# Routing a kernel's last batch before its first expert tiles, with its row scatters in one run

## The chip, the cores and the metric

The kernel runs on one NeuronCore of a Trainium2 chip. The metric is the device time of one execution in microseconds (us), the median of several runs. Engines: PE (TensorE, matmuls; PEld is its weight load, PEldq its sequencer), DVE (VectorE), ACT (ScalarE), POOL (GpSimd), SP (SyncE, whose queue issues most of the DMAs).

## The reference

Input `x` is 16 x 512 tokens of 128 channels. Two blocks are added to it, each normalised:

```python
x = x + _layernorm(attn(_layernorm(x), W_qkv, conv_w, W_z, W_b, W_a, dt_bias, A_log, W_out))
x = x + _layernorm(ffn(_layernorm(x), norm_scale, gate_w, gate_b, mlp1_w, mlp1_b, mlp2_w, mlp2_b))
# attn, per head of 8 (16 heads), a scan over the tokens:
S = S * exp(g_t); S = S + k_t (v_t * b_t)^T; o_t = q_t S
# ffn, on t = rms-normalised tokens:
logits = t @ gate_w + gate_b
top_v, top_i = top_k(logits, 2); probs = softmax(top_v)
y = sum over the 2 chosen experts e of probs * (swiglu(t @ w1[e] + b1[e]) @ w2[e] + b2[e])
```

There are 8 experts, so the 8192 tokens make 16384 rows of expert work.

## The kernel before

**Attention, batch by batch.** One hand-written software pipeline runs over the 16 batches of 512 tokens (0 to 15, `TAIL` = 15): projections and convolution on PE, activations on ACT, eight scans on DVE (line 586), eight products on POOL (`query_product`, L1234), `reduce_v` on PE (L339), then `project_out`, two norms, and `tokens` (ACT L1046), which writes the normalised tokens to `tr`. Every engine has its own instruction list, executed strictly in the order written; engines wait for one another by semaphores (`wait_ge`).

**Routing.** For each batch PE transposes the tokens (`t_transposes`, L363), ACT copies them (`tokens_T`, L1053), PE makes the `logits` (L369). For each pair of batches DVE then takes the two best experts (`take_logits` L637, `choose` L653 to L661, `mark` L664 to L669), ACT makes the shares (`shares`, L1057), PE counts positions (`positions`, L378 to L384), and DVE computes the row in the expert's region (`assign`, L675 to L691), which counts up `s_slot`. POOL's `scatter` (L1242) waits for `s_slot` and sends each batch's tokens to `routed_rows` in DRAM, 8 indirect DMAs a batch, 128 rows each.

**Expert tiles.** 72 tiles (`TILES`) of 256 rows, each of one expert. The row regions and the expert of the first `FULL` = 40 tiles are known before the last four batches are counted; the other 32 tiles come from a second table, and need every scatter landed. In one tile's life:

- SP loads the rows (`load_rows`, L1414) into slot t % 8 of `G`. From tile 8 on it first waits until the results of tile t-8 have landed (`m_out`, L1413). Every 8 tiles it loads 8 row addresses into registers (L1405).
- PE transposes them (L475), ACT and DVE split them in a high and a low half (`thi` L1154, `tlo` L869), PE forms the first product (12 matmuls, L485 to L487), ACT applies the gate (L1162), DVE limits, multiplies and lifts (L863, L877, L885), PE forms the second product (L520, L525), ACT weights it into slot t % 4 of `yw` (L1171, waits for the results of tile t-4 to have landed).
- POOL scatters the two halves to `expert_results` (`send_results`, L1327, two indirect DMAs a tile).

PE's step k runs `transposes(k+1)`, `first_product(k)`, `second_product(k-2)`; before every eighth tile it loads 8 expert numbers into registers (L555), used as addresses of the weights.

**The last batch.** Its transposes and logits are spread over PE's steps 1 and 2, DVE's part over its steps 3, 4 and 6 (L919 to L925), the tables over steps 7 and 8. POOL scatters batch 12 and 13, sends the results of 6 tiles (`EARLY`), scatters batches 14 and 15 (L1344, L1345), and then sends the rest. SP issues 8 writes of padding rows (L1432) between the loads of tile 15 and 16, after waiting for the final counts.

**The end.** After the last tile POOL waits for the last results (L1349), all engines meet at the end of the block, and a final block reads the results back (L1460), adds the two experts' rows (POOL L1490), adds the token's own (PE L1472, then L1477), and normalises (ACT L1497 to L1503, DVE L1511).

## Time and profile before

| | us |
|---|---|
| median of 3 runs (lowest, highest) | 731.11 (729.49, 731.63) |
| the profiled execution: its own time | 731.64 |
| its span in the trace | 729.9 |
| PE busy in the span | 630.4 (86%) |
| DVE, ACT, POOL busy | 550.4, 530.6, 470.8 |
| mean granted clock of PE | 0.941 |

The span is 1.7 us shorter than the execution's time. Times in the trace count from the span's start. Expert tiles run from about 430 us to 685 us. A matmul counts as busy from its start to its modelled end, so shares of a stage say less than the start times of a repeated instruction: the distance between one tile's `thi` (ACT L1154) and the next one's is the time of a tile.

### The profile page before, as it was taken

What the parts mean: (1) busy time and instruction counts of PE and PEld (TensorE: products, weight loads), DVE (VectorE), ACT (ScalarE), POOL (GpSimd) and SP (SyncE); (2) the same over time, 40 slices, a digit from 0 to 9 for tenths busy, and PEclk for the clock granted to TensorE, in tenths of its full rate; (3) what the DMA queues carried; (4) which work ended last, traced back from release to release, by engine and by line L of the source; (5) the groups of instructions that cost most, each with busy time, mean ns of one, the idle gap of its engine ahead of it and who ended that gap; (6) DMA issues with size and microseconds to landing.
All of it is one profiled execution on the core that took longest, in us unless ns stands there. A gap on an engine that the chain in (4) does not pass through costs nothing. (4 is left out here: it accounts for less than half of the span.)

```text
span 729.9 us, 13111 instructions
## 1 busy us (share of the span) xinstructions
PE 630.4 (86%) x3412; PEld 399.8 (55%) x3412; DVE 550.4 (75%) x1182; ACT 530.6 (73%) x1412; POOL 470.8 (65%) x489
## 2 busy tenths in 40 slices
PE   6599999999999999999997677843999999999395
PEld 4244554455455454545453347733888898888132
DVE  6888799878887898889888867832777786778036
ACT  5558899989898998898886347522677776776167
POOL 5053345876977877868678674576566776666491
PEclk9799999999999999999999579886999999999698
DMA  8524762564356435643564231214233332332296
GB/s 275 161 65 112 182 163 63 129 144 106 90 125 160 98 80 141 159 94 92 136 158 102 72 104 52 74 52 132 77 97 99 93 93 78 90 96 58 62 389 244
DMA packets 60402, 87.55 MB, mean 120 GB/s; under 512 B 9946, under 2 KB 30085, under 8 KB 60332
## 3 DMA queue, kind: packets, MB, share of 16 engines
q1 hardware_dynamic: 51100, 69.77, 35.4%
q0 software_dynamic: 8704, 16.93, 8.3%
q8 instruction: 31, 0.51, 0.3%
q14 instruction: 39, 0.32, 0.1%
q10 hardware_dynamic: 528, 0.02, 0.0%
HBM read 25.70 MB, written 24.29 MB: 68 GB/s over the span
## 5 line engine op out<-in xcount | busy, mean ns | idle before, releaser
L1234 POOL TENSOR_TENSOR Sv<-Sv,qs 128x512 f32<-128x512 f32 x128 | 158.5, 1268 | 72.5 <-DVE Sv L586 70.0
L1327 POOL DMA_INDIRECT expert_results<-w x144 | 142.9, 993 | 79.6 <-issue 43.0
L1242 POOL DMA_INDIRECT routed_rows<-tr,slot x128 | 126.3, 987 | 55.2 <-issue 35.9
L586 DVE TENSOR_TENSOR_SCAN Sv<-bank,kv 128x512 f32<-128x512 f32 x128 | 146.0, 1201 | 1.4
L339 PE MATMUL bank<-Sv,red 128*128 128x512 f32 x256 | 131.2, 620 | 9.4 <-POOL Sv L1234 8.8
L1154 ACT ACTIVATE thi<-bank,ns 128x256 f16<-128x256 f32 x72 | 34.2, 475 | 83.6 <-PE bank L475 82.5
L525 PE MATMUL bank<-w,kv 128*128 x576 | 88.7, 291 | 0.0
L485 PE MATMUL bank<-thi,w1hi 128*128 128x256 f16 x288 | 82.4, 286 | 1.8 <-DVE tlo L869 1.8
L869 DVE SCALAR_TENSOR_TENSOR tlo<-bank,ns,thi 128x256 f16<-128x256 f32 x72 | 34.8, 483 | 64.3 <-ACT thi L1154 64.3
L486 PE MATMUL bank<-thi,w1lo 128*128 128x256 f16 x288 | 82.2, 285 | 0.0
L487 PE MATMUL bank<-tlo,w1hi 128*128 128x256 f16 x288 | 82.0, 285 | 0.0
L525 PEld LDWEIGHTS bank<-w,kv 128*128 128x128 f32 x576 | 76.5, 193 | 2.2
L605 DVE TENSOR_TENSOR kv<-kv,bank 128x1024 f32<-128x1024 f32 x64 | 75.2, 1211 | 2.1 <-DMA kv<-vw 2.1
L282 PE MATMUL bank<-xhi,wchi 128*128 128x512 f16 x192 | 74.1, 386 | 2.1 <-DVE xlo L598 2.1
L283 PE MATMUL bank<-xlo,wchi 128*128 128x512 f16 x192 | 73.8, 385 | 0.0
L284 PE MATMUL bank<-xhi,wclo 128*128 128x512 f16 x192 | 73.8, 384 | 0.0
L339 PEld LDWEIGHTS bank<-Sv,red 128*128 128x128 f32 x256 | 45.1, 194 | 50.2 <-POOL Sv L1234 28.5
L885 DVE TENSOR_SCALAR kv<-bank,biasT 128x256 f32<-128x256 f32 x144 | 62.6, 476 | 5.1 <-PE bank L487 5.0
L1162 ACT ACTIVATE kv<-bank,biasT 128x256 f32<-128x256 f32 x144 | 60.7, 482 | 0.0
L475 PE MATMUL bank<-ident,w 128*128 128x128 f32 x144 | 29.6, 289 | 34.0 <-DMA w<-routed_rows 20.9
L877 DVE SCALAR_TENSOR_TENSOR kv<-kv 128x512 f32<-128x512 f32 x72 | 49.1, 682 | 0.1
L1171 ACT ACTIVATE w<-bank,w 128x128 f32<-128x128 f32 x144 | 44.3, 360 | 2.6 <-PE bank L525 2.6
(225 smaller groups left out, 1278.5 us busy)
## 6 DMA issues: line engine op xcount, KB each, us to landing
kv<-vw SPq DMA_DIRECT2D x128, 256.0 KB, 5.8
w<-routed_rows SPq DMA_DIRECT2D x72, 130.0 KB, 2.1
Y<-expert_results SPq DMA_DIRECT2D x16, 512.0 KB, 10.8
tr<-tr SPq DMA_DIRECT2D x16, 256.0 KB, 2.7
out_dram<-X SPq DMA_DIRECT2D x16, 256.0 KB, 3.7
expert_results<-w POOLq DMA_INDIRECT x144, 2.3
routed_rows<-pad SPq DMA_DIRECT2D x16, 130.0 KB, 3.3
w<-in_L_ffn_mlp_w_dram SPq DMA_DIRECT2D x1, 2048.0 KB, 15.9
```

Source lines behind the costliest of these rows:

```text
L282: pe.matmul(to, hi, xh, start=first, stop=False)
L283: pe.matmul(to, hi, xl, start=False, stop=False)
L339: pe.matmul(B_O[:], flat(red[:, v]), Sv[:, v], start=v == 0, stop=v == HD - 1).then_inc(s_red, 1)
L485: pe.matmul(at, w_hi, thi[:, p], start=True, stop=False)
L486: pe.matmul(at, w_lo, thi[:, p], start=False, stop=False)
L487: last = pe.matmul(at, w_hi, tlo[:, p], start=False, stop=True)
L525: last = pe.matmul(at, hid[:, p, c, h * P:(h + 1) * P], w, start=False, stop=c == 1)
L586: dve.tensor_tensor_scan(Sv[:, v], B_D[:], kv[:, v], 0.0, ALU.mult, ALU.add).then_inc(s_scan, 1)
L605: dve.tensor_tensor(two, two, B_K[:].unsqueeze(1).to_broadcast([P, 2, T]), ALU.mult).then_inc(s_kv, 1)
L1234: pool.tensor_tensor(Sv[:, v], Sv[:, v], qs[:, b % 2], ALU.mult).then_inc(s_qS, 1)
L1242: pool.indirect_dma_start(rows, bass.IndirectOffsetOnAxis(ap=slot[:, g % 2, h * C + c, k:k + 1], axis=0), tr[:, r, c, k, :], None).then_in ...
L1327: pool.indirect_dma_start(results, bass.IndirectOffsetOnAxis(ap=G[:, t % DEPTH, h, P + 1:W].bitcast(I32), axis=0), yw[:, t % RING, h], Non ...
```

## The change

- **Last batch first.** On PE, the last batch's transposes and logits stand between the first products of tiles 0 and 1, and its `positions` before tile 2's transposes. On DVE, its `take_logits`, `choose`, `mark` and `assign` stand before the work of step 1; `second_counts` moves from step 7 to 2, `second_table` from 8 to 4. On ACT, `tokens_T` and `shares` stand ahead of the first gate, which takes away two table loads. 
- **Scatters in one run.** POOL scatters batches 12 to 15 and only then sends results. Four of the scatters of batch 12 move in between the products of batch 15.
- **Group 6's positions** (batches 12 and 13) use bank `B_T` in place of `B_W`, so that `project_out(14)` does not wait for DVE's `assign`, which moves behind two scans.
- **One expert number a tile.** PE loads one value ahead of each tile in place of 8 ahead of every eighth.
- **Padding earlier.** SP's padding writes move ahead of the load of tile 8.
- **The end.** The wait for the last results moves from POOL's list, ahead of the meeting of the engines, to SP's list after it.

```diff
                     def project_out(b):
-                        after(pe, s_slot, (b - 1) // 2 if b < TAIL - 1 else NB // 2 - 1)
+                        after(pe, s_slot, (b - 1) // 2)
...
                         if k == TAIL - 1:
-                            positions(NB // 2 - 2, e, B_W)
+                            positions(NB // 2 - 2, e, B_T)
...
-                    for k in range(-1, TILES + 2):
-                        if 0 <= k < TILES and k % GROUP == 0:
-                            pe.wait_ge(m["m_exp"], 1 if k < FULL else 2)
-                            _, values = nc.values_load_multi_w_load_instructions(
-                                tab[0:1, 1, k:k + GROUP], engines=[mybir.EngineType.PE], min_val=0, max_val=E - 1)
...
+                    def load_expert(t):
+                        pe.wait_ge(m["m_exp"], 1 if t < FULL else 2)
+                        _, values = nc.values_load_multi_w_load_instructions(
+                            tab[0:1, 1, t:t + 1], engines=[mybir.EngineType.PE], min_val=0, max_val=E - 1)
+                        experts[t] = values[0]
+
+                    transposes(0)
+                    load_expert(0)
+                    transposes(1)
+                    load_expert(1)
+                    pe.wait_ge(s_w1, E)
+                    pe.wait_ge(s_w1l, E)
+                    first_product(0)
+                    t_transposes(TAIL)
+                    logits(TAIL, B_T)
+                    first_product(1)
+                    positions(NB // 2 - 1, TAIL, B_T)
+                    transposes(2)
+                    load_expert(2)
+                    pe.wait_ge(s_w2, 3)
+                    for k in range(2, TILES + 2):
                         if k + 1 < TILES:
                             transposes(k + 1)
...
+                        second_product(k - 2)
+                        if k + 1 < TILES:
+                            load_expert(k + 1)
...
                     scan(TAIL, 1)
+                    full_tiles()
+                    assign(NB // 2 - 2, B_T)
                     update(TAIL - 1)
...
+                    rows_low(0)
+                    rows_low(1)
                     dve.wait_ge(m["m_bias_s"], 1)
...
+                    lift(0)
+                    take_logits(TAIL, B_T)
+                    choose(NB // 2 - 1)
+                    mark(NB // 2 - 1)
+                    assign(NB // 2 - 1, B_T)
+                    for k in range(1, TILES + 1):
...
                     tokens(TAIL)
+                    tokens_T(TAIL)
+                    shares(NB // 2 - 1)
                     act.preload_act_table_set(GELU_SET)
...
                     query_product(TAIL, 1)
+                    scatter(TAIL - 3, 0, 1)
                     shift(TAIL - 1)
+                    scatter(TAIL - 3, 1, 2)
                     for v in range(2, HD):
                         query_product(TAIL, v)
-                    scatter(TAIL - 3)
+                    scatter(TAIL - 3, 2, C)
                     scatter(TAIL - 2, 0, 2)
                     shift(TAIL)
                     scatter(TAIL - 2, 2, C)
-                    for t in range(EARLY):
-                        send_results(t)
                     scatter(TAIL - 1)
                     scatter(TAIL)
-                    for t in range(EARLY, TILES):
+                    for t in range(TILES):
                         send_results(t)
-                    for q in range(RING):
-                        pool.wait_ge(m_out[q], landed(TILES - RING + q))
...
                 def _(sp):
+                    for q in range(RING):
+                        sp.wait_ge(m_out[q], landed(TILES - RING + q))
                     for b in range(NB):
                         sp.dma_start(Y[:, :, b], rv[:, :, b]).then_inc(o_in[b], 16)
```

How the order changes at three places. POOL from the first two products of batch 15 on, before (L1234 products, L1242 row scatters, L1327 results):

```order
L1234 TENSOR_TENSOR Sv<-Sv,qs 128x512 x2
L1229 TENSOR_TENSOR tb<-NEGM,tsc 128x4
L1234 TENSOR_TENSOR Sv<-Sv,qs 128x512 x6
L1242 DMA routed_rows<-tr,slot 69632x130 x12
L1229 TENSOR_TENSOR tb<-NEGM,tsc 128x4
L1242 DMA routed_rows<-tr,slot 69632x130 x4
L1327 DMA expert_results<-w 16384x128 x12
L1242 DMA routed_rows<-tr,slot 69632x130 x16
L1327 DMA expert_results<-w 16384x128 x132
```

The same place now (L1232, L1240 and L1325 are the same lines):

```order
L1232 TENSOR_TENSOR Sv<-Sv,qs 128x512 x2
L1240 DMA routed_rows<-tr,slot 69632x130 x2
L1227 TENSOR_TENSOR tb<-NEGM,tsc 128x4
L1240 DMA routed_rows<-tr,slot 69632x130 x2
L1232 TENSOR_TENSOR Sv<-Sv,qs 128x512 x6
L1240 DMA routed_rows<-tr,slot 69632x130 x8
L1227 TENSOR_TENSOR tb<-NEGM,tsc 128x4
L1240 DMA routed_rows<-tr,slot 69632x130 x20
L1325 DMA expert_results<-w 16384x128 x144
```

Before, 16 row scatters stand between the results of tiles 5 and 6; now none stands between results, and the first result stands behind all of them.

PE from the transposes of tile 0 on, before (each loaded value has two ISA instructions behind it):

```order
L475 MATMUL bank<-ident,w 128x128 x2
L555 TENSOR_LOAD tab
L555 ISA x16
L475 MATMUL bank<-ident,w 128x128 x2
L485 ISA
```

And now:

```order
L476 MATMUL bank<-ident,w 128x128 x2
L556 TENSOR_LOAD tab
L556 ISA x2
L476 MATMUL bank<-ident,w 128x128 x2
L556 TENSOR_LOAD tab
L556 ISA x2
L486 ISA
```

The load of 8 values, there 9 times in the program, becomes 72 loads of one value.

DVE from the halves of tiles 0 and 1 (`tlo`) on, before (L885 is `lift(0)`, L863 `limit(0)`):

```order
L869 SCALAR_TENSOR_TENSOR tlo<-bank,ns,thi 128x256 x2
L885 TENSOR_SCALAR kv<-bank,biasT 128x256 x2
L863 TENSOR_SCALAR kv<-kv 128x512
L869 SCALAR_TENSOR_TENSOR tlo<-bank,ns,thi 128x256
L877 SCALAR_TENSOR_TENSOR kv<-kv 128x512
```

And now:

```order
L872 SCALAR_TENSOR_TENSOR tlo<-bank,ns,thi 128x256 x2
L888 TENSOR_SCALAR kv<-bank,biasT 128x256 x2
L643 TENSOR_TENSOR lg<-bank,gb 128x32
L659 TENSOR_REDUCE m<-lg 128x8
L660 TENSOR_TENSOR eq<-lg,m 128x64
L661 TENSOR_TENSOR eq<-eq,rank 128x64
L662 TENSOR_REDUCE wm<-eq 128x8
L663 TENSOR_TENSOR one<-rank,wm 128x64
```

The whole routing of the last pair, 27 short instructions, now stands between `lift(0)` and `limit(0)`.

## Rows read from the trace of the kernel before

**Rows 1.** The page: busy us, share of the span and instructions of each engine

```profile
PE 630.4 (86%) x3412; PEld 399.8 (55%) x3412; DVE 550.4 (75%) x1182; ACT 530.6 (73%) x1412; POOL 470.8 (65%) x489
```

**Rows 2.** Windows: stretch, length, busy us of PE, PEld, DVE, ACT, POOL, PEclk, DMA

```profile
480.00:500.00 20.00, 6.48 (x45) 5.12 (x44) 4.05 (x10) 4.19 (x12) 15.43 (x16) 0.66 0.20 63
...
520.00:560.00 40.00, 38.17 (x345) 35.48 (x344) 32.17 (x74) 30.15 (x87) 28.93 (x30) 1.00 0.34 96
```

**Rows 3.** PE's waits from 430 to 690 us: total, times, longest

```profile
PE bank L475 <- DMA w<-routed_rows: 20.9, 3, 13.3
PE bank L475 <- issue: 13.1, 10, 2.7
```

**Rows 4.** ACT's timeline: `thi` of tiles 14, 15, 16, 17, 18 and 71 (the last)

```profile
497.91 0.47 ACT L1154 ACTIVATE thi<-bank,ns 128x256 f16<-128x256 f32 x1 [14.80 <-PE bank L475]
...
501.62 0.48 ACT L1154 ACTIVATE thi<-bank,ns 128x256 f16<-128x256 f32 x1 [1.59 <-PE bank L475]
...
511.60 0.47 ACT L1154 ACTIVATE thi<-bank,ns 128x256 f16<-128x256 f32 x1 [7.87 <-PE bank L475]
...
515.99 0.47 ACT L1154 ACTIVATE thi<-bank,ns 128x256 f16<-128x256 f32 x1 [2.28 <-PE bank L475]
...
518.63 0.47 ACT L1154 ACTIVATE thi<-bank,ns 128x256 f16<-128x256 f32 x1 [0.54 <-PE bank L475]
...
669.50 0.48 ACT L1154 ACTIVATE thi<-bank,ns 128x256 f16<-128x256 f32 x1 [0.92 <-PE bank L475]
```

**Rows 5.** POOL's timeline: end of batch 13, first row of batch 14, results of tile 6

```profile
440.76 1.14 POOL L1242 DMA_INDIRECT routed_rows<-tr,slot  x1 [0.30 <-issue]
...
470.66 0.96 POOL L1242 DMA_INDIRECT routed_rows<-tr,slot  x1 [0.30 <-issue]
...
491.32 1.00 POOL L1327 DMA_INDIRECT expert_results<-w  x1 [0.30 <-issue]
```

**Rows 6.** SP's timeline: the padding writes, between the loads of tiles 15 and 16

```profile
500.87 3.99 SPq L1432 DMA_DIRECT2D routed_rows<-pad  x8
```

**Rows 7.** The steps of the last batch's routing: timelines of ACT, PE and DVE

```profile
436.81 1.65 ACT L1046 ACTIVATE tr<-X,tb,tsc 128x128 f32<-128x128 f32 x4 [0.50 <-POOL tb L1229]
...
415.64 1.06 PE L363 MATMUL bank<-ident,tr 128*128 128x128 f32 x4
...
441.57 0.62 ACT L1053 ACTIVATE tTs<-bank 128x512 f32<-128x512 f32 x1
...
444.06 0.96 PE L369 MATMUL bank<-gw,tTs 128*128 128x8 f32 x8
...
447.62 0.18 DVE L637 TENSOR_TENSOR lg<-bank,gb 128x32 f32<-128x32 f32 x1
...
449.63 0.17 DVE L661 TENSOR_TENSOR pd<-m 128x8 f32<-128x8 f32 x1
...
455.60 0.35 PE L384 MATMUL bank<-mask,ones_b 128*128 128x8 bf16 x8
...
462.45 0.17 DVE L691 CAST slot<-slotf 128x16 int32<-128x16 f32 x1
```

**Rows 8.** One group load of expert numbers on PE's sequencer, 530 to 545 us; the wait

```profile
L555 PEldq FUSED_REGOPS  x8: 146/146/151, 535.4 to 537.4; - x8
L555 PEldq TENSOR_LOAD <-tab x1: 590/590/590, 534.7 to 534.7; - x1
...
537.80 0.41 PE L475 MATMUL bank<-ident,w 128*128 128x128 f32 x2 [0.95 <-issue]
...
L473 PEldq EVENT_SEMAPHORE  x2: 51/51/51, 537.7 to 539.4; - x2
```

**Rows 9.** The end: POOL's last result, its drain, PE's and POOL's first instructions after

```profile
684.07 0.98 POOL L1327 DMA_INDIRECT expert_results<-w  x1 [0.30 <-issue]
...
L278 POOLq DRAIN  x1: 2037/2037/2037, 686.4 to 686.4; - x1
...
688.77 9.95 PE L1472 MATMUL bank<-Sv,ident 128*128 128x512 f32 x16 [12.19 <-PEq L278]
```

More of the change, by code:

```diff
@@ L263, in build_program @@
             PARTS = ((0, FULL), (FULL, TILES))
-            EARLY = 6
             def bank_y(t):
@@ L359, in t_transposes @@
                         pe.wait_ge(s_xlo, min(b + 3, NB))
+                        if b == TAIL - 1:
+                            pe.wait_ge(s_slot, NB // 2 - 1)
                         if b == TAIL:
@@ L551, in _ @@
                     pe.wait_ge(s["bias_row"], 16 * (1 + SPARE))
-                    for k in range(-1, TILES + 2):
-                        if 0 <= k < TILES and k % GROUP == 0:
-                            pe.wait_ge(m["m_exp"], 1 if k < FULL else 2)
-                            _, values = nc.values_load_multi_w_load_instructions(
-                                tab[0:1, 1, k:k + GROUP], engines=[mybir.EngineType.PE], min_val=0, max_val=E - 1)
-                            for i in range(GROUP):
-                                experts[k + i] = values[i]
+                    def load_expert(t):
[3 more added lines that the diff above has]
+                        experts[t] = values[0]
@@ L559, in _ @@
+                    pe.wait_ge(s_w2, 3)
+                    for k in range(2, TILES + 2):
                         if k + 1 < TILES:
                             transposes(k + 1)
-                        if k == 0:
-                            pe.wait_ge(s_w1, E)
-                            pe.wait_ge(s_w1l, E)
-                        if 0 <= k < TILES:
+                        if k < TILES:
                             first_product(k)
-                        if k == 1:
-                            t_transposes(TAIL)
@@ L568, in _ @@
-                        if k == 2:
-                            pe.wait_ge(s_w2, 3)
-                        if k >= 2:
-                            second_product(k - 2)
-                        if k == 2:
-                            logits(TAIL, B_T)
-                        if k == 5:
-                            positions(NB // 2 - 1, TAIL, B_T)
+                        second_product(k - 2)
+                        if k + 1 < TILES:
+                            load_expert(k + 1)
                         if k == 10:
@@ L856, in _ @@
                             gate(k)
-                        if k == TAIL - 1:
-                            full_tiles()
-                            assign(NB // 2 - 2, B_W)
                     def limit(t):
@@ L903, in _ @@
                     update(TAIL)
+                    rows_low(0)
+                    rows_low(1)
                     dve.wait_ge(m["m_bias_s"], 1)
-                    for k in range(-1, TILES + 1):
-                        if k >= 1:
-                            limit(k - 1)
+                    lift(0)
[4 more added lines that the diff above has]
+                    for k in range(1, TILES + 1):
+                        limit(k - 1)
                         if k + 1 < TILES:
                             rows_low(k + 1)
-                        if k >= 1:
-                            hidden(k - 1)
+                        hidden(k - 1)
                         if k == FULL:
                             dve.wait_ge(m["m_bias_s"], 2)
-                        if 0 <= k < TILES:
+                        if k < TILES:
                             lift(k)
-                        if k == 1:
+                        if k == 2:
                             dve.wait_ge(m["m_rs3"], 1)
                             dve.tensor_tensor(shift3[:], NEGM[:], RS3[:], ALU.mult).then_inc(m["m_sh3"], 1)
-                        if k == 3:
-                            take_logits(TAIL, B_T)
-                            choose(NB // 2 - 1)
-                        if k == 4:
-                            mark(NB // 2 - 1)
-                        if k == 6:
-                            assign(NB // 2 - 1, B_T)
-                        if k == 7:
                             dve.wait_ge(s_route, links)
                             second_counts()
-                        if k == 8:
+                        if k == 4:
                             second_table()
@@ L1215, in _ @@
                             gated(k)
-                        if k == 1:
-                            tokens_T(TAIL)
-                        if k == 4:
-                            act.preload_act_table_set(LOG_SET)
-                            shares(NB // 2 - 1)
-                            act.preload_act_table_set(GELU_SET)
                     act.preload_act_table_set(LOG_SET)
@@ L1425, in _ @@
                     copy_rows(TAIL)
-                    for t in range(GROUP, 2 * GROUP):
-                        load_rows(t)
                     sp.wait_ge(m["m_count"], 1)
@@ L1433, in _ @@
                                      pad[:]).then_inc(m["m_pad"], 16)
-                    for t in range(2 * GROUP, FULL):
+                    for t in range(GROUP, FULL):
                         load_rows(t)
```

## The prediction

> **What bounds the kernel now.** The page's first part [rows 1] names PE, busy for 86% of the span. The windows say where it is not: from 480 to 500 us it works for 6.48 of 20 us at a granted clock of 0.66, while POOL is the busiest engine (15.43 us); from 520 us on it is busy nearly always and the clock is 1.00 [rows 2]. The waits [rows 3] give two causes, both in front of a tile's transposes (L475): 20.9 us for the rows of a tile that are not there yet, three times, 13.3 us the longest; and 13.1 us of "issue", ten times, where PE waited for nothing but its own sequencer.
>
> The time of a tile is the distance between two `thi` [rows 4]. Undisturbed it is 518.63 - 515.99 = 2.64 us. Tiles 14 and 16 come after waits of 14.80 and 7.87 us. From tile 16 to tile 71 the 55 steps take 669.50 - 511.60 = 157.90 us, and 55 x 2.64 would be 145.2: the other 12.7 us lie at every eighth tile (tile 17 comes after 4.39 us in place of 2.64), except the third of PE's waits for rows, which I put at 1.0 us (20.9 less 13.3 less about 7).
>
> Why tile 14 is late stands in POOL's list [rows 5]: from 470.66 to 491.32 us it sends the 16 row scatters of batches 14 and 15, 20.66 us, 1.29 each, and the results of tile 6 stand behind them. They start at 491.32, and `thi` of tile 14, whose rows may only be loaded when the results of tile 6 have landed, starts at 497.91: **6.59 us from a first result to the tile eight further on**. Why tile 16 is late stands in SP's list: behind tile 15's load come 8 padding writes from 500.87 to 504.86 [rows 6], with a load of registers on either side.
>
> **The change, part by part.**
>
> *1. When can the scatters start?* They wait for `s_slot` of the last pair. I add up its chain from where ACT is free: `tokens(15)` starts at 436.81 now, 0.50 of it a wait for POOL's `tb`, which stood behind a scatter [rows 7]; now POOL reaches that instruction with nothing to do, so tokens run from 436.3 to 437.95. Then the transposes 1.06 (the price at the lower clock, since PE will have waited for the tokens), `tTs` 0.62, logits 0.96, `take_logits` 0.18; `choose` from 447.62+0.18 to 449.80, 2.0, in eight steps of 0.25; `mark` five such steps, 1.25; positions twice 0.35; the seven steps of `assign` behind the positions 1.75. That is 8.5 us, and with seven handovers between engines at 0.1 (my choice; the gap after `choose` is less) 9.2: **447.2 us**, against 462.62 before [rows 7]. POOL has finished batch 13 at 441.9 [rows 5], as before: the four scatters moved between the products fill time in which POOL waited, and the last products start no later. Nothing is gained by them.
>
> *2. The run and its stall.* 16 scatters, 20.66 us, bring the first result to 468.0. ACT may not write tile 4's results, nor SP load tile 8, before tile 0's results have landed, so PE runs out of work in its seventh step, at about 463 (five tiles at some 3 us from 448), and waits until `thi` of tile 8 at 468.0 + 6.59 = **474.6**. One stall of some 10 us stands where 13.3 and 6.9 were. PE resumes at the lower clock: 501.62 - 497.91 = 3.71 for the next tile [rows 4], so tile 9 at 478.3. From there 2.64 a tile, and 0.3 for `biases(1)` in step 10: tile 16 at 478.3 + 18.5 + 0.3 = 497.1 in place of 511.60. **-14.5 us.**
>
> Step 1 and 2 of DVE, ACT and PE now wait for the routing, with limits, gates and second products of tiles 0 to 3 queued behind it, about 8 us of delay. The cover is POOL's run: tile 3 needs to be weighted by 475, and at 2.9 a tile it is by 462.
>
> *3. One number a tile.* A group load on PE's sequencer starts at 534.7: 0.59 for the load, then 8 values at 0.29 each (535.4 to 537.4 is seven steps), and the array is idle 0.95 [rows 8], about 1.14 with the cold start. So the sequencer was some 1.9 us ahead. A single load costs at most 0.65 + 0.28 = 0.93 of the sequencer (all of the 0.59 fixed), at least 0.4 (an eighth of it). After the group load the sequencer issues a whole tile, from 537.7 to 539.4 [rows 8], in 1.7 us. At most 1.7 + 0.93 = 2.63 of 2.64: it fits, so I take **nothing** for 63 loads in the steady stretch; the cover is the array's own work, and without it the price is 0.93 a tile. Of the 12.7 us at every eighth tile, 1.0 stays: **-11.7 us**.
>
> The Trainium skill ("Runtime: NRT & Kernel Launch", instruction fetch mechanics) says that such a load costs about 200 ns a register, even in bulk. By that a group of eight would take 1.6 us where the trace shows 0.59, and a single one 0.2; the trace decides, and the sum would be the same by both.
>
> *4. Padding.* The final counts now come two of DVE's steps after the slots, at about 452 us. Two register loads on SP, 2.9 each by the parts of PE's [rows 8], and the writes, 4.0 [rows 6], end at about 462, before tile 0's results, sent from 468.0, can have landed: nothing, covered by the stall; without it 4.0 + 2.9.
>
> *5. The end.* POOL's last result is issued at 684.07 to 685.05; it waited for the landing, and drained from 686.4 for 2.04 us before the engines met at 688.7 [rows 9]. Now the drain can begin at 685.1: **-1.3 us**, if it is as long. At least nothing, if the drain is what waits for the landing. SP's wait after the meeting then costs nothing, since the results land by 686.4, and the engines meet at 687.4. PE's block of 16 matmuls (9.95 us) and the loads both start as much earlier.
>
> *6. Taken at nothing:* two table loads fewer on ACT, covered by the stall; project_out(14) earlier, since POOL's products set the end of batch 15, and they start after the same scans.
>
> **Sum**: 731.64 - 14.5 - 11.7 - 1.3 = **704.1 us**. The profiled execution stands 0.5 above the median of the runs, so I say 703.8.
>
> **The rivals.**
>
> *A. POOL becomes the bound.* 144 results at 0.98 + 0.30 [rows 9], with the longer ones among them 1.29, take 186 us; from 468.0 they end at 654.2, while the sum has them at 685.05 - 26.2 = 658.9. POOL is thus 98% busy, and begins behind: tile 5 is weighted after `thi` of tile 9, 478.3, and POOL reaches it at 468.0 + 5 x 2.58 = 480.9, up to 2.6 later. A result must be out 6.59 us before the `thi` of the eighth tile after it, and is ready less than four tiles (10.6) before: 4.0 us of slack at most, so a slow landing may pass on to PE. Against: the backlog melts by 0.05 a tile. If each eighth tile waits 0.8 us: +6.4, **710**. Chance 0.13.
>
> *B. The routing takes longer than its parts*, because DVE and ACT take their first-tile work between: scatters start at 452. +5, **709**. Chance 0.08.
>
> *C. The sequencer just misses*: 1.7 + 0.93 is close to 2.64. At 0.15 a tile, 63 x 0.15: **713**. Chance 0.10.
>
> *D. Slower.* Each single load stops the sequencer where it is no longer ahead, since it also waits each tile for `tlo`, and PE's array stands idle for the load every time: 63 x 0.93 = 58.6, **762**. It decides from 27.5 / 63 = 0.44 us exposed per tile. Against it: 1.9 us of lead at the group load, and the load ran beside matmuls. Chance 0.05.
>
> By the skill's 200 ns a register the exposed load would be 0.2 + 0.28, and this rival would end at 734, about where the kernel is.
>
> *E. The stall only moves*: PE waits at tile 8 as long as it did at tiles 14 and 16, because results and loads of tiles 8 to 15 follow one another at POOL's pace with padding in between; only the group loads and the end are gained: **718**. Chance 0.03.
>
> **How the numbers follow.** The forecast has 0.61. Its own range is 700 to 709: the chain of part 1 has 2 us of doubt on either side, part 5 may give nothing, the wait for rows near the end may go, and a single load may cost a few hundredths. With A and B in full and a part of C the range is 699 to 713, which leaves out D, E and the rest of C. A measurement of this kernel tells about 0.3% from no change, 2 us. Faster 0.93, same 0.02, slower 0.05.
>
> **What the new profile would show.** Right: POOL has 16 scatters in a row from about 447 to 468, then results without a break; one wait of PE of about 10 us before tile 8's transposes, and none at tiles 14 and 16; `thi` every 2.64 us with no longer step at every eighth; last result issued at about 658; engines meet about 2.3 us after it. Wrong: "issue" in front of most transposes (C, D); "DMA w" there again and again (A); the first of the last 16 scatters after 450 (B); a second long stall before tile 17 (E).

## The result and the profile after

The changed kernel takes **714.12 us** (713.55 to 714.34) beside 731.37 us of the kernel before on the same chip: ratio 0.9767, 95% interval 0.9748 to 0.9786, faster by 2.3%. The forecast was 703.8 us, its range 699 to 713. The sign is right, but about 10 us of the forecast gain of 27.5 did not come. The profiled execution took 714.34 us, its span is 712.6 us. Line numbers from here on are those of the changed kernel.

The page of the changed kernel, its first part, answers to [rows 1]; below it two windows, as in [rows 2]:

```profile
PE 629.8 (88%) x3412; PEld 399.2 (56%) x3412; DVE 552.5 (78%) x1182; ACT 528.2 (74%) x1410; POOL 470.9 (66%) x489
```

```profile
480.00:500.00 20.00, 18.81 (x149) 16.12 (x147) 12.65 (x29) 11.20 (x33) 12.62 (x13) 0.95 0.30 82
520.00:560.00 40.00, 39.52 (x358) 36.70 (x356) 32.53 (x75) 31.02 (x90) 29.37 (x31) 1.00 0.37 101
```

From 480 to 500 us PE is now busy for 18.81 us at a granted clock of 0.95, where it was busy for 6.48 us at 0.66. Its waits from 430 to 690 us, as in [rows 3]:

```profile
PE bank L476 <- DMA w<-routed_rows: 12.4, 5, 10.4
PE bank L1468 <- PEq L277: 11.1, 1, 11.1
PE bank L486 <- DVE tlo L872: 3.9, 2, 2.2
PE bank L521 <- ACT w L1173: 1.4, 6, 0.2
PE bank L1468 <- DVE X L1507: 1.2, 1, 1.2
PE bank L364 <- ACT tr L1048: 1.2, 1, 1.2
PE bank L476 <- issue: 1.0, 2, 0.6
```

"issue" fell from 13.1 to 1.0 us, and one stall for rows, 10.4 us, stands for 13.3 and about 7. Two small rows are part of the miss. There are five waits for rows, where the forecast had one; the other four hold 2.0 us. And PE waits six times, 0.2 us each, for ACT's weighting in front of the second product (L521). The kernel before has this wait too, six times, and the forecast had no term for it:

```profile
PE bank L520 <- ACT w L1171: 3.1, 6, 2.0
```

ACT's timeline with `thi` of tiles 7, 8, 9, 10, 16 and 71, as [rows 4]:

```profile
464.30 0.47 ACT L1156 ACTIVATE thi<-bank,ns 128x256 f16<-128x256 f32 x1 [1.05 <-PE bank L476]
...
478.37 0.47 ACT L1156 ACTIVATE thi<-bank,ns 128x256 f16<-128x256 f32 x1 [11.96 <-PE bank L476]
...
482.82 0.47 ACT L1156 ACTIVATE thi<-bank,ns 128x256 f16<-128x256 f32 x1 [2.34 <-PE bank L476]
...
485.98 0.47 ACT L1156 ACTIVATE thi<-bank,ns 128x256 f16<-128x256 f32 x1 [1.05 <-PE bank L476]
...
505.07 0.47 ACT L1156 ACTIVATE thi<-bank,ns 128x256 f16<-128x256 f32 x1 [0.54 <-PE bank L476]
...
654.03 0.48 ACT L1156 ACTIVATE thi<-bank,ns 128x256 f16<-128x256 f32 x1 [0.95 <-PE bank L476]
```

This divides the miss. The span is 17.3 us shorter than before:

| stretch | forecast | measured | missing |
|---|---|---|---|
| to `thi` of tile 8 | 474.6 | 478.37 | 3.8 |
| tile 8 to 16 | 22.5 | 26.70 | 4.2 |
| tile 16 to 71 | 146.2 | 148.96 | 2.8 |
| tile 71 to POOL's last result issued | 15.55 | 14.82 | -0.7 |
| from there to the first read-back | 2.4 | 3.40 | 1.0 |

(15.55 is 685.05 - 669.50 of [rows 4, 9].) Behind the read-back it is 40.35 us in place of 41.15.

**Where the first 3.8 us went.** They begin in the last batch of attention, where the forecast took the products as not moved. DVE's timeline of the kernel before, from batch 14's gate (`gz`) on, and the start of POOL's third product (products and scans are counted from 0, so this is product 2):

```profile
398.86 0.69 DVE L614 TENSOR_TENSOR gz<-bank,zr 128x512 f32<-128x512 f32 x1
399.47 0.41 DVE L754 SCALAR_TENSOR_TENSOR w<-first_row,count 128x256 f32<-128x256 f32 x1
399.80 0.16 DVE L675 TENSOR_SCALAR wa<-p 128x8 f32<-128x8 f32 x1
```

```profile
412.46 7.38 POOL L1234 TENSOR_TENSOR Sv<-Sv,qs 128x512 f32<-128x512 f32 x6 [2.07 <-DVE Sv L586]
```

The same engine in the changed kernel, and then POOL's timeline:

```profile
398.20 0.69 DVE L620 TENSOR_TENSOR gz<-bank,zr 128x512 f32<-128x512 f32 x1
...
400.11 2.34 DVE L592 TENSOR_TENSOR_SCAN Sv<-bank,kv 128x512 f32<-128x512 f32 x2
402.36 2.88 DVE L760 SCALAR_TENSOR_TENSOR w<-first_row,count 128x256 f32<-128x256 f32 x1
405.16 0.16 DVE L681 TENSOR_SCALAR wa<-p 128x8 f32<-128x8 f32 x1
```

```profile
402.46 2.49 POOL L1232 TENSOR_TENSOR Sv<-Sv,qs 128x512 f32<-128x512 f32 x2
408.10 1.01 POOL L1240 DMA_INDIRECT routed_rows<-tr,slot  x1 [3.15 <-DVE slot L697]
409.41 0.96 POOL L1240 DMA_INDIRECT routed_rows<-tr,slot  x1 [0.30 <-issue]
411.18 0.20 POOL L1227 TENSOR_TENSOR tb<-NEGM,tsc 128x4 f32<-128x4 f32 x1 [0.81 <-ACT tsc L1042]
411.89 0.98 POOL L1240 DMA_INDIRECT routed_rows<-tr,slot  x1 [0.51 <-issue]
413.18 0.96 POOL L1240 DMA_INDIRECT routed_rows<-tr,slot  x1 [0.30 <-issue]
414.16 2.48 POOL L1232 TENSOR_TENSOR Sv<-Sv,qs 128x512 f32<-128x512 f32 x2
```

The same DVE operation (`full_tiles`, L760) takes 2.88 in place of 0.41 us: it lies beside POOL's two query products (402.46 to 404.95) and ends at 405.24, 0.3 us behind them. And POOL's product 2 stands behind the shift and four scatters. From the start of `gz` to product 2 it is 15.96 us (398.20, 414.16), where it was 13.60 (398.86, 412.46): 2.4 us more, of which 0.7 do not show in the absolute times, since this gate starts that much earlier. The Trainium skill ("SBUF — State Buffer", section "SBUF: two separate sides") says that DVE and GpSimd share one port pair as an exclusive lock, for a DVE operation with two SBUF inputs or in a two-port mode, and that "the other fully blocks". This trace agrees: L760 has two inputs in SBUF, and it took 2.88 us. The rows do not show which of the two came first, since DVE's starts 0.10 us earlier than POOL's and is the one that waits.

The rest: the last routing's slots are ready at 449.66 and the first of the 16 scatters starts at 449.93, forecast 447.2. The run ends with the first result at 471.70, forecast 468.0: 21.77 us for the 16 in place of 20.66, since four of them last 1.14 to 1.40 us in place of 0.96. From the first result to `thi` of tile 8 it is 6.67 us, forecast 6.59.

### The profile page after: what moved, and what is told of

It reads as the page before. It is cut to its first block and busy times, and to the rows that moved or that the text cites. A ratio compares the mean times of both kernels' runs of the same rounds, so it can differ in the third digit from the quotient of the medians.

```text
span 712.6 us, 13172 instructions
## 1 busy us (share of the span) xinstructions
PE 629.8 (88%) x3412; PEld 399.2 (56%) x3412; DVE 552.5 (78%) x1182; ACT 528.2 (74%) x1410; POOL 470.9 (66%) x489
## 5 line engine op out<-in xcount | busy, mean ns | idle before, releaser
L1232 POOL TENSOR_TENSOR Sv<-Sv,qs 128x512 f32<-128x512 f32 x128 | 158.5, 1272 | 68.1 <-DVE Sv L592 65.8
L1325 POOL DMA_INDIRECT expert_results<-w x144 | 144.0, 1000 | 53.4 <-issue 45.6
L1240 POOL DMA_INDIRECT routed_rows<-tr,slot x128 | 125.5, 981 | 65.3 <-issue 35.3
L338 PE MATMUL bank<-Sv,red 128*128 128x512 f32 x256 | 131.2, 620 | 15.2 <-POOL Sv L1232 14.6
L486 PE MATMUL bank<-thi,w1hi 128*128 128x256 f16 x288 | 80.8, 281 | 3.9 <-DVE tlo L872 3.9
L1507 DVE SCALAR_TENSOR_TENSOR X<-bank,rs,X 128x128 f32<-128x128 f32 x64 | 18.0, 344 | 32.4 <-ACT rs L1499 32.4
```

What stands on the lines that cost most here:

```text
L338: pe.matmul(B_O[:], flat(red[:, v]), Sv[:, v], start=v == 0, stop=v == HD - 1).then_inc(s_red, 1)
L486: pe.matmul(at, w_hi, thi[:, p], start=True, stop=False)
L1232: pool.tensor_tensor(Sv[:, v], Sv[:, v], qs[:, b % 2], ALU.mult).then_inc(s_qS, 1)
L1240: pool.indirect_dma_start(rows, bass.IndirectOffsetOnAxis(ap=slot[:, g % 2, h * C + c, k:k + 1], axis=0), tr[:, r, c, k, :], None).then_in ...
L1325: pool.indirect_dma_start(results, bass.IndirectOffsetOnAxis(ap=G[:, t % DEPTH, h, P + 1:W].bitcast(I32), axis=0), yw[:, t % RING, h], Non ...
```

## The experiments

Totals are compared by their ratio to the kernel before on the same chip; 0.001 is 0.7 us, and each ratio has an interval of about 0.002 to either side. Small effects are therefore read in the traces, between two marks of one trace. The change once more gave 713.75 us, ratio 0.9767 (0.9753 to 0.9782), thi(8) to thi(16) 26.60 and thi(16) to thi(71) 148.21 us:

> The changed kernel itself, once more, as the yardstick for the run beside it: 714 us, thi(8) to thi(16) 26.7 us, thi(16) to thi(71) between 147 and 149.5 (by how many results land slowly).

### Is it the flags' place, or the scatters ahead of the products?

```diff
+                    full_tiles()
                     product(TAIL, 0)
                     scan(TAIL, 0)
                     scan(TAIL, 1)
-                    full_tiles()
                     assign(NB // 2 - 2, B_T)
```

> The change, with the flags of the full tiles (full_tiles) back ahead of the last batch's first product; all else as changed. Theory, port: in the change this DVE operation lies beside POOL's query products and takes 2.88 us in place of the 0.41 us that it took before; back in its old place it takes about 0.4 us, the assignment of batches 12 and 13, the last scans, the first load of rows and thi(0) all come 2.0 to 2.5 us earlier, and the time is 714.1 - 2.3 = 711.8 us. Rival, scatters ahead: the start of batch 15 is late because four scatters of batch 12 now stand ahead of POOL's last six products; then thi(0) moves by under 0.7 us and the time stays within 0.7 us of 714.1.

714.03 us, ratio 0.9771: nothing gained, though the flags are back at 0.42 us. DVE's timeline says why:

```profile
399.08 0.42 DVE L760 SCALAR_TENSOR_TENSOR w<-first_row,count 128x256 f32<-128x256 f32 x1
...
402.98 2.43 DVE L681 TENSOR_SCALAR wa<-p 128x8 f32<-128x8 f32 x1
```

An operation on 128x8 elements now takes 2.43 us. The wait has passed to the next operation without PSUM that lies beside POOL's products. The theory named the cause and picked a cure that doesn't touch it. The second edit moves the scatters back:

```diff
                     query_product(TAIL, 1)
-                    scatter(TAIL - 3, 0, 1)
                     shift(TAIL - 1)
-                    scatter(TAIL - 3, 1, 2)
                     for v in range(2, HD):
                         query_product(TAIL, v)
-                    scatter(TAIL - 3, 2, C)
+                    scatter(TAIL - 3)
```

> The change, with the four moved scatters of batch 12 back behind POOL's last query products. Theory, port: the products start when the scans, which are late from the slow flags operation, have delivered, so nothing is gained, thi(0) stays within 0.5 us of 433.2, and the four scatters are merely paid later (up to 4 us on the first result, if nothing covers them: 714 to 717 us). Rival, scatters ahead: the products start about 1.7 us earlier (412.5), thi(0) comes about 1.7 to 2 us earlier, and the time is about 712.2 us.

712.83 us, ratio 0.9759, which the intervals cannot tell from the change. POOL's product 2 starts 13.33 us behind scan 0 (412.72, 399.39) in place of 14.05 (414.16, 400.11): the scatters cost 0.7 us there, less than the rival wanted, more than my theory did. The third edit moves the flags and the assignment:

```diff
                     scan(TAIL, 1)
+                    product(TAIL, 1)
+                    product(TAIL, 2)
                     full_tiles()
                     assign(NB // 2 - 2, B_T)
                     update(TAIL - 1)
-                    product(TAIL, 1)
-                    product(TAIL, 2)
```

> The change, with the flags of the full tiles and the assignment of batches 12 and 13 behind DVE's products 1 and 2 of the last batch (which read PSUM) in place of ahead of them. Putting the flags alone elsewhere moved the 2.4 us only to the next operation of the assignment. Theory, shared port: whatever DVE operation with operands in SBUF alone comes first beside POOL's two query products waits until they end; products 1 and 2 read PSUM and fill just this time, so flags and assignment run with no such wait, scan 2 starts at about 9.7 us behind scan 0 in place of 12.05, and thi(0) and the first result come 2.3 us earlier: 711.8 us. Rival, the work itself: the assignment's 12 operations and the update cost what they cost on DVE's path, the wait shows up again at another of them; scan 2 stays 12 us behind scan 0 and the time within 0.7 us of 714.1.

713.31 us, ratio 0.9770: again nothing in the total. Scan 2 does start 10.04 us behind scan 0 in place of 12.05, but POOL's product 2 14.31 us behind it: the batch's end now hung on POOL's list, where scatters 3 and 4 of batch 12 stood until 413.7 us behind a shift that waits for the later `update`. So both lists were changed at once, POOL's as in the second diff above, and DVE's:

```diff
                     scan(TAIL, 1)
-                    full_tiles()
-                    assign(NB // 2 - 2, B_T)
+                    product(TAIL, 1)
                     update(TAIL - 1)
-                    product(TAIL, 1)
                     product(TAIL, 2)
+                    full_tiles()
+                    assign(NB // 2 - 2, B_T)
                     product(TAIL, 3)
```

> The change, with DVE's order product 1, update of batch 14, product 2, flags, assignment, product 3, and with POOL's four moved scatters of batch 12 back behind its last products. In the run with the assignment behind the products, DVE's path was 2.0 us shorter, but POOL's product 2 did not come earlier: it stood behind the shift of batch 14 (which waits for the update) and two scatters. Theory, three locks in a row: with update and scatters out of the way too, POOL's product 2 starts at about 11.2 us behind scan 0 in place of 14.05, and thi(0) comes 2.5 us earlier at the same start: 711.6 us. Rival: yet another wait takes its place, thi(0) stays within 0.7 us: 713.5 to 714.5.

**710.14 us, ratio 0.9714** (0.9696 to 0.9733), 3.9 us faster than the change. POOL's timeline:

```profile
401.75 2.49 POOL L1232 TENSOR_TENSOR Sv<-Sv,qs 128x512 f32<-128x512 f32 x2
406.22 0.20 POOL L1227 TENSOR_TENSOR tb<-NEGM,tsc 128x4 f32<-128x4 f32 x1 [1.98 <-ACT tsc L1042]
410.28 7.38 POOL L1232 TENSOR_TENSOR Sv<-Sv,qs 128x512 f32<-128x512 f32 x6 [3.85 <-DVE Sv L592]
```

Product 2 starts 10.87 us behind scan 0 (399.41) and now waits for nothing but the scan; the flags (L760, behind POOL's first two products) take 0.41 us; `thi` of tile 0 comes 29.35 us behind scan 0 in place of 33.11. My 2.5 us were too few. The run holds the second edit and the third, with `update` moved as well; what each part gives by itself inside it was not run. The lock's own share is seen at scan 2 of the third edit: 2.0 us. Not all of the 3.9 us is what the change had lost. From the start of `gz` to product 2 it is now 12.77 us (397.51, 410.28), against 15.96 in the change and 13.60 in the kernel before: 2.4 us are brought back, and 0.8 are a gain beyond it.

### One bank, and the biases

`ONE_BANK` is the tile from which the second products use two PSUM banks in turn; `biases(1)` makes the biases of the later tiles.

```diff
-            ONE_BANK = 11
+            ONE_BANK = 7
...
-                        if k == 10:
+                        if k == 6:
                             biases(1)
...
-                        if k == 11:
+                        if k == 7:
                             copy_biases(1)
```

> The change, with the bias matmuls of the second part four steps earlier (behind the products of step 6 in place of 10, their copy at step 7), and with the second bank for the second products from tile 7 on in place of 11. Theory, single bank: tiles wait 0.51 us each for the one bank until it is doubled (steps of 3.15 us in place of 2.64), and the bias matmuls cost 1.2 us in a step where PE is behind, nothing in the stall ahead of thi(8); so four steps of 0.51 and the 1.2 go: -3.2 us, 710.9 us, steps thi(10) to thi(14) of 2.64. Rival, POOL's backlog: the tiles after the run of scatters are set by the results that POOL still has to send, and the bank is only what shows; then the steps stay near 3.15, now with a wait for G, and the time is within 1 us of 714.1.

710.95 us, ratio 0.9732 (0.9714 to 0.9749). From thi(8) to thi(16) it is 23.56 us (479.03, 502.59) in place of 26.70: 3.1 of the 3.2 expected, and the small wait of 0.2 us for ACT's weighting is gone from PE's list. The rival is out. The run moved the bank and the biases together. Steps 11, 13 and 14 went from 3.15 to 2.64 us, and step 12 from 4.36: three times 0.51 for the bank, and 1.7 for the step that had both. In PE's timeline of the change this is how a step with one bank looks: the second product (L521) may not start before ACT has weighted the one before out of the same bank. The last row is the next tile's transposes:

```profile
486.98 0.27 PE L488 MATMUL bank<-tlo,w1hi 128*128 128x256 f16 x1
487.49 0.23 PE L521 MATMUL bank<-b2p,ones 128*128 x1 [0.24 <-ACT w L1173]
...
488.71 0.38 PE L476 MATMUL bank<-ident,w 128*128 128x128 f32 x2
```

And with two banks, one matmul behind the other:

```profile
508.71 0.27 PE L488 MATMUL bank<-tlo,w1hi 128*128 128x256 f16 x1
508.82 0.22 PE L521 MATMUL bank<-b2p,ones 128*128 x1
```

From start to start that is 0.51 us in place of 0.11: 0.40 of the 0.51 us that a step loses, though the wait's own row says 0.24.

### Slow landings

In the change, tile 26 is one of seven that come late. The second send of tile 18's results (POOL), the load of tile 26 that waits for its landing (SP), and PE:

```profile
524.34 0.98 POOL L1325 DMA_INDIRECT expert_results<-w  x1 [0.31 <-issue]
```

```profile
529.42 0.33 SPq L1410 DMA_DIRECT2D w<-routed_rows  x1
```

```profile
531.70 0.44 PE L476 MATMUL bank<-ident,w 128*128 128x128 f32 x2 [0.48 <-DMA w<-routed_rows]
```

From send to load it is 5.08 us, where most tiles have 2.5 to 3.2. The cure to try was a ninth slot:

```diff
-            RING, GROUP, DEPTH = 4, 8, 8
+            RING, GROUP, DEPTH = 4, 8, 9
...
-                            sp.wait_ge(m_out[t % RING], landed(t - DEPTH))
+                            sp.wait_ge(m_out[(t - DEPTH) % RING], landed(t - DEPTH))
```

> The change, with nine slots of gathered rows in place of eight, so that a tile's load waits for the results of the tile nine before it. Theory, slow landings: behind tile 16 seven loads go out 4.0 to 5.1 us after the second send of the results that they wait for, in place of 2.5, and PE then waits for rows, 3.7 us in all; one more slot gives each load one tile's time (2.64) more, so that these waits go (-3.7), and thi(9), not thi(8), waits for the first result, so that thi(9) comes at about 478.4 in place of 482.8 (-4.4): 706 us, between 704.5 and 709.7. Rival, the loop itself: the long steps behind tile 16 come from PE's or ACT's own order, and the first stall only moves by a tile that is as late; then 713 to 714.5 us.

711.06 us, ratio 0.9729 (0.9708 to 0.9750): 2.8 us faster, not 8. The mechanism is right and the sum forgot POOL. From tile 16 to 71 it takes 648.18 - 502.98 = 145.20 us, exactly 55 x 2.64. The same group of PE over this stretch, in the change (505 to 654 us) and with nine slots (503 to 648 us):

```profile
L476 PE MATMUL bank<-ident,w 128*128 128x128 f32 x111 | 21.7, 276 | 2.1 <-DMA w<-routed_rows 2.0
```

```profile
L476 PE MATMUL bank<-ident,w 128*128 128x128 f32 x110 | 21.0, 273 | 0.0
```

At the first stall 3.6 us are gained by tile 9, and 1.0 is lost again by tile 16. At the end POOL sends without a pause and is behind: its last result starts 15.84 us after thi(71) in place of 13.84. Its timeline:

```profile
653.55 1.16 POOL L1325 DMA_INDIRECT expert_results<-w  x1 [0.30 <-issue]
...
656.29 0.98 POOL L1325 DMA_INDIRECT expert_results<-w  x1 [0.30 <-issue]
```

So PE is done 6.35 us earlier (both counted from thi(7)), and POOL 4.35.

### Single loads, with and without the rest

The change with eight numbers loaded at every eighth tile again, in the new place:

```diff
                     def load_expert(t):
...
-                            tab[0:1, 1, t:t + 1], engines=[mybir.EngineType.PE], min_val=0, max_val=E - 1)
-                        experts[t] = values[0]
+                        if t % GROUP == 0:
...
+                                tab[0:1, 1, t:t + GROUP], engines=[mybir.EngineType.PE], min_val=0, max_val=E - 1)
+                            for i in range(GROUP):
+                                experts[t + i] = values[i]
```

> The change, with PE's expert numbers loaded eight at a time again, every eighth tile, in the new place (behind the second products); the rest as changed. Theory: the grouped load and its eight register moves are exposed at every eighth tile; the tiles from 16 to 71 take 157 to 158 us in place of 149: +9 us, 723 us. Rival, the loads were never the cause (the gain came from the earlier routing alone): within 1 us of 714.1.

722.73 us, ratio 0.9904 (0.9880 to 0.9928), 10 us slower than the change; thi(16) to thi(71) is 156.11 us. PE's group from 506 to 662 us has its "issue" back:

```profile
L476 PE MATMUL bank<-ident,w 128*128 128x128 f32 x110 | 21.2, 275 | 9.3 <-issue 9.3
```

And the kernel before with single loads and nothing else:

```diff
-                        if 0 <= k < TILES and k % GROUP == 0:
...
-                                tab[0:1, 1, k:k + GROUP], engines=[mybir.EngineType.PE], min_val=0, max_val=E - 1)
...
                             logits(TAIL, B_T)
+                        if k + 1 < TILES:
...
+                                tab[0:1, 1, k + 1:k + 2], engines=[mybir.EngineType.PE], min_val=0, max_val=E - 1)
+                            experts[k + 1] = values[0]
```

> The kernel before, with one expert number loaded a tile behind the second products; nothing else of the change. Theory: the gain of this part stands by itself, thi(16) to thi(71) in 148 to 150 us in place of 157.9, the stall ahead of thi(14) stays: 731.4 - 9 = 722.4 us, between 721 and 724. Rival, the two parts help each other (the gain appears only when POOL is not behind): 726 us or more.

719.98 us, ratio 0.9862 (0.9839 to 0.9885); thi(16) to thi(71) is 148.10 us. So this part alone gives 10.1 of the 17.1 us, and the rest of the change 7.0 (0.9904); they add up.

### The order of results and scatters

```diff
+                    for t in range(6):
+                        send_results(t)
                     scatter(TAIL - 1)
                     scatter(TAIL)
-                    for t in range(TILES):
+                    for t in range(6, TILES):
                         send_results(t)
```

> The change, with the results of six tiles sent ahead of the last sixteen scatters, as before. Theory, one stall wherever it stands: the scatters take 21 to 22 us of POOL's time and PE stalls once either way; now it stands ahead of thi(14) in place of thi(8), results 0 to 5 go out as they are ready, but POOL idles between them, so that the run of scatters starts only at 474 and ends at 495.5; thi(16) at 507 to 509 in place of 505.1: 716 to 718 us. Rival, the order of results and scatters decides nothing: 714.1 within 1 us. A third: the scatters ahead of all results are what costs the change its time, and this order is faster, under 712.

719.17 us, ratio 0.9857 (0.9833 to 0.9880): slower than the change by 6.6 us, the first theory's sign with more than its size. The scatters start at 475.65, PE waits 14.6 us for tile 14's rows, and thi(16) is at 509.83. That all scatters stand in one run ahead of the results is a real part of the gain.

### Padding

```diff
                     copy_rows(TAIL)
+                    for t in range(GROUP, 2 * GROUP):
+                        load_rows(t)
                     sp.wait_ge(m["m_count"], 1)
...
-                    for t in range(GROUP, FULL):
+                    for t in range(2 * GROUP, FULL):
```

> The change, with the padding writes of SP behind the loads of tiles 8 to 15, as before. Theory: the padding ahead of them lay in SP's wait for the first result and was worth nothing there; behind tile 15's load SP's four microseconds of issues delay load 16, but the stream has 3 to 4 us of slack at that place: thi(16) at 505 to 506 and the span within 0.7 us of 712.6. Rival: the padding costs PE up to 4 us there: thi(16) at 507 or later.

720.24 us in one run (0.986 of the kernel before), thi(8) to thi(16) 31.97 us in place of 26.70: my theory here was wrong. thi(16) is at 509.85, the rival's side. SP's timeline:

```profile
496.10 0.33 SPq L1410 DMA_DIRECT2D w<-routed_rows  x1
499.33 4.00 SPq L1428 DMA_DIRECT2D routed_rows<-pad  x8
506.93 2.10 SPq L1410 DMA_DIRECT2D w<-routed_rows  x4
```

From load 15 to load 16 it is 10.83 us, in place of 3.60 (496.39, 499.99). In the change 4.67 us lie between load 16 and its transposes, and a load that PE waits for needs 2.2 of them, so only 2.5 of the 7.2 us are covered. The forecast's own sentence, "without it 4.0 + 2.9", stood closer.

### The wait at the end

```diff
                     for t in range(TILES):
                         send_results(t)
+                    for q in range(RING):
+                        pool.wait_ge(m_out[q], landed(TILES - RING + q))
...
                 def _(sp):
-                    for q in range(RING):
-                        sp.wait_ge(m_out[q], landed(TILES - RING + q))
                     for b in range(NB):
```

> The change, with the wait for the last results back on POOL ahead of the end of its block. Theory: from the end of POOL's last result to the first Y load 3.4 to 3.5 us pass, as in the kernel before, in place of 3.0: this part of the change gave 0.45 us, not the 1.3 us forecast, since the drain of POOL itself waits for the landings either way. Rival, as forecast: 1.3 us more.

One run: 715.58 us, and 4.66 us from POOL's last result to the first read-back (667.83, 672.49). The same edit, five more runs:

> The change with the last wait back on POOL ahead of the end of its block. As forecast: 1.3 us slower than the change beside it, 715.3 us, and 4.7 us from POOL's last result to the first read-back. Rival, POOL's drain waits for the landings either way: 0 to 0.5 us slower, about 3.5 us.

714.04 us, ratio 0.9763, beside 0.9767 of the change: the total cannot tell them apart. The trace can. POOL's drain at the block's end, in the change and with the wait on POOL (the run at 714.04 us; duration in ns, start in us):

```profile
L277 POOLq DRAIN  x1: 9048/9048/9048, 662.8 to 662.8; - x1
```

```profile
L277 POOLq DRAIN  x1: 3017/3017/3017, 669.1 to 669.1; - x1
```

The gap is 3.40 us in both profiles of the change and 4.65 in both with the wait: 1.25 us, the forecast's 1.3. But against the kernel before, with a gap of 3.68 (685.05, 688.73), only 0.3 came: there the drain took 2.04 us [rows 9], and with the same wait in the changed kernel it takes 3.02.

### All three together

Nine slots, the bank from tile 7 on, and both orders of the run at 710.14 us:

> The change, with update, flags and assignment of the run above, the second bank from tile 7 on, and nine slots of rows. Theory, the three costs are apart: -2.5 (shared port), -3.1 (bank), and nine slots -3.0 at the first stall and -3.7 in the long loop, with POOL as the bound at the end: its 72 sends of 2.57 us from a first result at 469 end at 656.5 to 657.5 in place of 668.9: 702.5 us, between 701 and 705. Rival, POOL's backlog takes it back: two of the three gains overlap, 706 to 709.

**703.56 us, ratio 0.9624** (0.9606 to 0.9642), the fastest of all: inside the 701 to 705 expected and 10.5 us below the change. The three alone gave 3.9, 2.6 and 2.8; the 1.2 us over are within what the intervals leave open. From tile 11 to tile 71 PE has one step longer than 2.64 us (3.03). POOL's results follow one another with no more than the usual 0.30 between them from 469.61 to 659.18 us, 144 in 189.6 us, 2.63 a tile, and the last tile's leave 6.07 us after ACT has them ready (650.85, 656.92): in this stretch POOL is the bound.

## Why the prediction was off, point by point

- **Part 1, "the last products start no later. Nothing is gained by them."** This step failed first. From the gate to product 2 it is 15.96 us, in the kernel before 13.60: 2.4 us later, because the flags wait beside POOL's products and the scatters and the late `update` stand ahead of product 2. Of the 3.9 us of the run at 710.14 us, this much answers the miss; the rest is a gain that the forecast had not counted on. I had counted every instruction that moved, and not what ran beside it. Of the 2.7 us by which the first scatter is late, the tokens bring 2.0 (438.31, forecast 436.3); the chain from them to the scatter took 11.6 us, forecast 10.9.
- **Part 2, the run of scatters.** 21.8 for 20.7 us. That they lengthen beside DVE's work on SBUF is argued from their place only; no run tested it. First result to thi(8): right.
- **Part 2, "from there 2.64 a tile, and 0.3 for `biases(1)`".** The largest step that failed: wrong by 3.5 us. 2.64 was read from tile 17 on, where two banks are in use; up to ONE_BANK it is 3.15 (482.82 to 485.98), and the step with the biases takes 4.36. bank7 gives 3.1 of them back. The other 0.7 of the stretch is its first step, 4.45 us where [rows 4] had 3.71. The trace of the kernel before showed both prices already, at its tiles 11 and 12 (`thi` of tile 10 starts at 470.24, so the steps are 3.15 and 4.36):

```profile
473.39 0.47 ACT L1154 ACTIVATE thi<-bank,ns 128x256 f16<-128x256 f32 x1 [1.06 <-PE bank L475]
...
477.75 0.47 ACT L1154 ACTIVATE thi<-bank,ns 128x256 f16<-128x256 f32 x1 [2.26 <-PE bank L475]
```

- **Part 3, single loads: right.** "Issue" fell to 1.0 us, and with nine slots the 55 steps take just 55 x 2.64, so 63 loads cost nothing there. In PE's queue a single load takes 0.30 us and its value's move 0.15 (below), inside the forecast's bounds. What is missing, 2.8 us, is not this part's: slow landings pass on to PE, as rival A feared, with 3.8 us where the forecast had left 1.0. Nine slots take all of it.
- **Rival A** was priced as a steady lag. From tile 5 to 51 POOL's first send starts 0.8 us after the result is ready (20 and 21: up to 1.4), and from 52 to 69 0.9 to 2.6 us after; what reaches PE are single slow landings. POOL becomes the bound only once PE is faster.
- **Rival B** (452 us for the first scatter) came half true: 449.93 is 2.7 us late, through a cause that it didn't name. **C**, **D** and **E** did not happen.
- **Part 4, padding at nothing: right** in its new place (457.53 to 462.3, and SP's first load behind it is at 475.50); behind load 15 it would cost 5.3.
- **Part 5, "if it is as long":** it was not. Moving the wait gives 1.25 us in the changed kernel, but the drain there takes 3.02 us and not 2.04, so 0.3 us came against the kernel before.

In sum 3.8 + 4.2 + 2.8 - 0.7 + 1.0 is 11.1 us, less 0.8 behind the read-back 10.3; 714.34 less 704.1 is 10.2. The run of all three ends at 703.56 us. That it is so near the forecast is in part luck: it lacks the three costs that the forecast had missed, but it also gains at product 2 and at the first stall where the forecast had no gain, and POOL takes some of that back at the end.

The rows behind part 3, PE's queue from 520 to 560 us in the change, as [rows 8]:

```profile
L556 PEldq TENSOR_LOAD <-tab x15: 297/301/311, 521.3 to 559.2; - x15
L556 PEldq FUSED_REGOPS  x15: 151/151/151, 521.7 to 559.5; - x15
```

## What to carry to other kernels

When an operation moves, list what the other engines run beside its new place, DVE's operations without PSUM against POOL's above all, and follow the next wait behind the one that goes: here two edits gave nothing clear of noise one by one, and 3.9 us together and with `update` moved. Take the time of a loop's step from the stretch that has the same buffers in use, since a step read elsewhere can belong to another loop. And before a faster engine is credited with its whole gain, add up the engine behind it over the whole stretch, as POOL's 144 sends here.

## What the runs showed of the hardware that I had not expected

- A DVE operation on 128x8 elements without PSUM took 2.43 us beside two POOL products that follow each other (f1_flags_early), and a DVE product that reads PSUM took 1.19 us there in the run at 710.14 us. The first waited for both products, not for one; the Trainium skill ("SBUF — State Buffer", section "SBUF: two separate sides") has the pair held for one instruction.
- Loading registers took 0.30 us for one and 0.59 for eight on PE's queue, so by my estimate from these two about 0.26 + 0.04 a register. The Trainium skill ("Runtime: NRT & Kernel Launch", instruction fetch mechanics) says about 200 ns a register even in bulk. These loads read `tab`, a tile in SBUF, and the trace shows more than that for one register and a fifth of it for each further one.
- From the second send of a tile's results to the load that their landing releases it was mostly 2.5 to 3.2 us, and 4.0 to 5.1 us for eight of the 56 tiles from 16 on. The eight are 22, 26, 34, 46, 54, 62, 66 and 70, every one two past a multiple of four, and so are the seven with 4.0 us or more in the profile of the change once more (18, 22, 34, 38, 50, 58, 70). So something with a period of four tiles has a part in it, of which this kernel has several (the ring of four result slots with its four semaphores, eight sends). Why stays open; a ninth slot only covers it.
- POOL's drain at the end of a block took 2.04 us in the kernel before and 3.02, twice, in the changed one with the same wait ahead of it. Why stays open.
